# Spectral row modes kept in single precision, and added with half-array matmuls, in a two-layer convolution kernel

## The diff under test

`row_modes` is held in single precision. Its partition halves now hold the even and the odd spectral rows instead of high and low halves. ScalarE copies two channels at once and VectorE's subtraction is gone. ScalarE also copies the modes of each row pair into a small contiguous tile (`stage`, three in each period), and TensorE adds a pair with two single-precision matmuls, each on one half of the array's rows, instead of four 16-bit ones on all of them. The matmuls in `rows` are 64 output partitions and 256 columns wide instead of 128 and 512.

```diff
     rows = (H // STRIPS * strip + 2 * k - 1 + r) % H
+    rows = rows.reshape(STRIPS, 2, Q // 2, 2).transpose(3, 0, 1, 2)
...
-        cols_hi = keep("cols_hi", [P, W], F16)
-        cols_lo = keep("cols_lo", [P, W], F16)
+        cols = keep("cols", [P, W])
...
-                        done(nc.vector.tensor_copy(cols_hi[:], cols_basis[:]))
-                        tt(cols_lo[0:64], cols_basis[0:64], cols_hi[0:64], ALU.subtract)
...
-            row_modes = sb("row_modes", [P, 2, KB, C, Q + 2], F16)
+            HALF = Q // 2
+            row_modes = sb("row_modes", [P, 2, KB, C, HALF + 1])
...
+            staged = sb("staged", [P, 3, P])
...
                     def add(p, back):
-                        pe.wait_ge(edge_rows, p.b + 1)
+                        pe.wait_ge(is_staged, nth(p) + 1)
                         if not isinstance(nth(p), int) or nth(p) - back > 0:
                             pe.wait_ge(x1_ready, nth(p) - back)
+                        pe.sem_inc(pe_waits, 1)
                         for j in range(2):
-                            for basis, begin in ((cols_hi, True), (cols_lo, False)):
-                                last = nc.tensor.matmul(
-                                    area[1 if p.c % 3 == 2 else 0][:, j],
-                                    row_modes[:, p.par, :, :, ds(p.i * 12 + 2 * p.c + j, 1)].rearrange(
-                                        "p m c q -> p (m c q)"),
-                                    basis[:], start=begin, stop=not begin)
+                            half = slice(64 * j, 64 * j + 64)
+                            last = nc.tensor.matmul(
+                                area[1 if p.c % 3 == 2 else 0][:, j],
+                                staged[half, p.c % 3], cols[half], start=True, stop=True)
                         last.then_inc(add_done, 1)
-                    def rows(b, o, place, bank):
-                        pe.wait_ge(one_ready, b * C + o + 1)
-                        lhs = y_one[:, place].rearrange("p d m -> p (d m)")
-                        nc.tensor.matmul(row_banks[bank], lhs, rows_hi[:], start=True, stop=False)
-                        nc.tensor.matmul(row_banks[bank], lhs, rows_lo[:], start=False, stop=True
-                                         ).then_inc(rows_done, 1)
+                    def rows(b, g, place, bank):
+                        pe.wait_ge(one_ready, b * GROUPS + g + 1)
+                        pe.sem_inc(pe_waits, 1)
+                        for n in range(2):
+                            lhs = y_one[:, place, n]
+                            for basis, begin in ((rows_hi, True), (rows_lo, False)):
+                                for j in range(2):
+                                    last = nc.tensor.matmul(
+                                        row_banks[bank][64 * j:64 * j + 64, 2 * Q * n:2 * Q * (n + 1)], lhs,
+                                        basis[:, 2 * Q * j:2 * Q * (j + 1)], start=begin, stop=not begin)
+                        last.then_inc(rows_done, 1)
...
                             if after_rows is not None:
-                                pe.wait_ge(rows_low, after_rows)
+                                pe.wait_ge(rows_kept, after_rows)
                             add(p, 2)
...
                         if with_rows:
                             pe.wait_ge(x1_ready, nth(pair(ch, 8)) + 1)
-                            for n in range(2):
-                                rows(ch.b + 1, o + n, n, 2 + n)
+                            rows(ch.b + 1, g, ch.um - 1, 2)
...
-                    def rows(b, par, o, bank):
-                        act.wait_ge(rows_done, b * C + o + 1)
+                    def rows(b, par, g, bank):
+                        act.wait_ge(rows_done, b * GROUPS + g + 1)
                         nc.scalar.copy(
-                            row_modes[:, par, :, ds(o, 1), 0:Q].rearrange("p m c q -> p (m c) q"),
-                            row_banks[bank].rearrange("p (m q) -> p m q", m=KB)).then_inc(rows_high, 1)
-
-                    def one_channel(b, o, place):
+                            row_modes[:, par, :, ds(g * 2, 2), 0:HALF].rearrange("p m c q -> p c m q"),
+                            row_banks[bank].rearrange("p (c m q) -> p c m q", c=2, m=KB)).then_inc(rows_kept, 1)
+                    def one_group(b, g, place):
                         act.wait_ge(src_ready, b * SRC + SRC)
+                        nc.scalar.copy(y_one[:, place], y_t[:, :, ds(g * 2, 2)].rearrange("p m c -> p c m")
+                                       ).then_inc(one_ready, 1)
+                    def stage(p):
+                        if not isinstance(nth(p), int) or nth(p) > 2:
+                            act.wait_ge(add_done, nth(p) - (1 if isinstance(p.i, int) and p.c < 2 else 2))
+                        act.wait_ge(edge_rows, p.b + 1)
                         nc.scalar.copy(
-                            y_one[:, place], y_t[:, :, ds(o, 1)].rearrange("p m c -> p c m").broadcast_to([P, 2, 2 * M2])
-                        ).then_inc(one_ready, 1)
+                            staged[:, p.c % 3].rearrange("p (m c) -> p m c", m=KB),
+                            row_modes[:, p.par, :, :, ds(p.i * 6 + p.c, 1)].rearrange("p m c q -> p m (c q)")
+                            ).then_inc(is_staged, 1)
...
-                            for n in range(2):
-                                rows(ch.b + 1, 1 - ch.par, o + n, 2 + n)
+                            rows(ch.b + 1, 1 - ch.par, g, 2)
                         if not short(ch):
                             high(ch, I_, ch.b * LAST if fixed(ch) and ch.um == 0 else count(v, LAST))
-
-                    with act.Fori(0, C // BANKS) as i:
+                        for k in range(10, 13):
+                            p = pair(ch, k, has_next)
+                            if p is not None:
+                                stage(p)
...
-                    def low_rows(b, par, o, bank):
-                        dve.wait_ge(rows_high, b * C + o + 1)
-                        lo = slice(64, P)
-                        ap = row_modes[lo, par, :, ds(o, 1), 0:Q].rearrange("p m c q -> p (m c) q")
-                        nc.vector.tensor_tensor(ap, row_banks[bank][lo].rearrange("p (m q) -> p m q", m=KB), ap,
-                                                ALU.subtract).then_inc(rows_low, 1)
...
-                        if with_rows:
-                            for n in range(2):
-                                low_rows(ch.b + 1, 1 - ch.par, o + n, 2 + n)
...
-                    with dve.Fori(0, C // BANKS - 1) as i:
-                        for u in range(BANKS):
-                            low_rows(0, 0, i * BANKS + u, u)
-                            one_channel(0, i * BANKS + BANKS + u, u)
```

More of the change, by code:

```diff
@@ L342, in two_conv_layers @@
             w_max = sb("w_max", [P, 4])
-            cols_basis = sb("cols_basis", [P, W])
             rows_basis = sb("rows_basis", [P, H])
@@ L388, in _ @@
                     load_coeff(1, 1)
-                    sp.dma_start(cols_basis[:], idft_w).then_inc(bases_in, 16)
+                    sp.dma_start(cols[:], idft_w).then_inc(bases_in, 16)
                     sp.dma_start(rows_basis[:], idft_h).then_inc(bases_in, 16)
@@ L404, in _ @@
                 def _(pool):
-                    for n, t in enumerate((proj_all[:], w_group[:], cols_lo[:])):
+                    for n, t in enumerate((proj_all[:], w_group[:])):
                         if n:
@@ L490, in _ @@
                     act.wait_ge(weights_turned, 1)
-                    act.wait_ge(zeroed, 3)
+                    act.wait_ge(zeroed, 2)
                     for at, group, r_out, row in tap_blocks():
@@ L550, in phase_c_constants @@
                     def phase_c_constants():
-                        dve.wait_ge(zeroed, 3)
                         dve.wait_ge(bases_in, 32)
-                        done(nc.vector.tensor_copy(cols_hi[:], cols_basis[:]))
-                        tt(cols_lo[0:64], cols_basis[0:64], cols_hi[0:64], ALU.subtract)
                         done(nc.vector.tensor_copy(rows_hi[:], rows_basis[:]))
@@ L803, in two_conv_layers @@
             src_ready, one_ready = sem("src_ready"), sem("one_ready")
-            rows_done, rows_high, rows_low = sem("rows_done"), sem("rows_high"), sem("rows_low")
+            is_staged = sem("is_staged")
+            rows_done, rows_kept = sem("rows_done"), sem("rows_kept")
             moved, edge_rows = sem("moved"), sem("edge_rows")
@@ L808, in two_conv_layers @@
             SRC = 3
+            GROUPS = C // 2
             xv = x.rearrange("b c (q m) w -> b m c q w", m=2)
@@ L1118, in period @@
                         product_r(ch)
-                        o = ch.i * 4 + 2 * (ch.um - 1)
+                        g = ch.i * 2 + (ch.um - 1)
                         waits_rows = has_next and (not fixed(ch) or ch.um == ROWED + 1)
```

(53 more changed lines are left out.)

## What the kernel has to compute

```python
# layer 0
x_ft = rfftn(gn(x), axes=(-2, -1))
out_modes = einsum('bcij,oijc->boij', x_ft[:, :, :32, :32], proj_coeff)
x = x + irfftn(out_modes placed in the first 32 x 32 modes, s=(512, 512))
# layer 1
x = x + conv5x5(gn(x), weight)          # reflect padding
```

## Baseline

| what | value |
|---|---|
| time, median of 3 runs | 4730.06 us (4727.04 to 4731.52) |
| the profiled execution | 4726.72 us, span 4724.8 us |
| busy: PE, DVE, ACT, POOL | 4291.9, 4407.0, 2027.7, 1244.8 us |
| window 2000 to 3000 us: PE, DVE, ACT busy | 942.15, 949.47, 489.90 us |
| window 905 to 943 us (row modes of the first sample): DVE, PE, ACT busy | 34.67, 20.07, 18.64 us |
| ACT copy of one channel's row modes (L1153), median of 256 | 582 ns |
| DVE subtraction of one channel (L1286), median of 256 | 695 ns |
| two ACT copies y_one<-y_t (L1159), 128x128 | 0.74 us |
| starts of four successive matmuls of `add` (L1062) | 2306.35, 2306.56, 2306.78, 2307.00 us |
| starts of four successive matmuls of `rows` (L1072, L1073) | 2084.35, 2084.57, 2084.78, 2085.00 us |

### Its profile

One profiled execution on the slowest core, in us unless ns is written; L12 is line 12 of the kernel. 1 busy time (PEld: TensorE's weight loads), 2 busy tenths in 40 slices (PEclk: granted clock), 3 DMA queues, 4 the chain that ended last, 5 costly groups with the idle time before them and its releaser, 6 DMA issues.

```text
span 4724.8 us, 154990 instructions
## 1 busy us (share of the span) xinstructions
PE 4291.9 (91%) x59666; PEld 2402.1 (51%) x59666; DVE 4407.0 (93%) x4548; ACT 2027.7 (43%) x3246; POOL 1244.8 (26%) x535
## 2 busy tenths in 40 slices
PE   7999995379999999899999999999999999999998
PEld 3444444145554555455545554555455545555555
DVE  8898897899999999999999999999999999999998
ACT  1222221245544554455445544554455445544444
POOL 0000000033333333333333333333333333333332
PEclk9998996689999999999999999999999999999999
DMA  9898893245665566556655665566556655565665
GB/s 400 364 395 347 359 396 102 64 109 143 150 147 140 144 150 146 137 143 150 147 141 143 150 147 141 143 150 148 140 144 149 147 138 145 148 150 145 154 155 122
DMA packets 372647, 830.51 MB, mean 176 GB/s; under 512 B 70144, under 2 KB 71424, under 8 KB 339328
## 3 DMA queue, kind: packets, MB, share of 16 engines
q1 hardware_dynamic: 372352, 826.53, 62.2%
HBM read 554.66 MB, written 271.58 MB: 175 GB/s over the span
## 4 chain that ended last, share of the span: by engine, by line
DVE 43%; issue 17%; PE 6%; ACT 5%; SPq 4%; DVEq 2%; POOL 2%; DMA 2%; ACTq 1%; POOLq 0%
DVE e_ring L1333 11%; DVE x_ring L1318 10%; DVE split L1347 5%; PE acc L1048 5%; DVE y L1364 4%; DVE y L1356 4%; ACT split L1173 4%; DVE point L1338 3%; DVE row_modes L1286 3%; SPq L909 2%; POOL point L997 2%; DVE point L1342 1%; DMA x_ring<-x 1%; ACT row_modes L1153 1%; SPq L926 1%
## 5 line engine op out<-in xcount | busy, mean ns | idle before, releaser
L1048 PE MATMUL acc<-split,taps 64*64 64x512 f16 x43104 | 2596.9, 378 | 146.7 <-DVE y L1356 76.4
L1048 PEld LDWEIGHTS acc<-split,taps 64*64 64x64 f16 x43104 | 1437.0, 107 | 1152.8 <-issue 318.4
L1347 DVE SCALAR_TENSOR_TENSOR split<-point,cur,split 128x1032 f16<-128x1032 f32 (+1 forms) x872 | 1159.3, 1334 | 154.2 <-ACT split L1173 153.9
L997 POOL TENSOR_TENSOR point<-e_ring 128x1032 f32<-128x1032 f32 (+1 forms) x352 | 829.3, 2356 | 1636.6 <-DVE split L1347 1628.0
L1173 ACT ACTIVATE split<-point,cur 128x1032 f16<-128x1032 f32 (+1 forms) x872 | 968.5, 1134 | 45.3 <-PE acc L1048 25.3
L997 POOL TENSOR_TENSOR point<-x_ring 128x1032 f32<-128x1032 f32 (+1 forms) x176 | 413.7, 2350 | 1081.3 <-DVE e_ring L1333 864.9
L295 DVE BATCH_NORM_STATS2 bn<-x_pair 128x6 f32<-128x512 f32 x1024 | 620.0, 678 | 67.9 <-DMA x_pair<-x 39.5
L1318 DVE SCALAR_TENSOR_TENSOR x_ring<-area,cur,x_ring 128x1024 f32<-128x1024 f32 x520 | 649.5, 1276 | 16.8 <-DMA x_ring<-x 10.7
L1333 DVE SCALAR_TENSOR_TENSOR e_ring<-x_ring 128x2064 f32<-128x2064 f32 (+2 forms) x353 | 635.0, 1799 | 0.0
L1048 PE MATMUL acc<-split,center 64*64 64x512 f16 x8256 | 604.5, 381 | 0.0
L212 PE MATMUL z_ps<-x_pair,basis_h 128*64 128x512 f32 x2048 | 473.3, 605 | 63.8 <-DMA x_pair<-x 60.0
(11 more groups left out here) (141 smaller groups left out, 2619.1 us busy)
## 6 DMA issues: line engine op xcount, KB each, us to landing
x_ring<-x SPq DMA_DIRECT2D x2056, 128.0 KB, 2.6
x_pair<-x SPq DMA_DIRECT2D x128, 2048.0 KB, 13.6
result<-y SPq DMA_DIRECT2D x2048, 128.0 KB, 2.4
coeff_raw<-coeff_re SPq DMA_DIRECT2D x32, 128.0 KB, 2.8
coeff_raw<-coeff_im SPq DMA_DIRECT2D x32, 128.0 KB, 2.9
x_ring<-x SPq DMA_DIRECT2D x48, 64.0 KB, 2.4
modes_store<-modes_y SPq DMA_DIRECT2D x1, 2048.0 KB, 6.3
y_modes<-modes_store SPq DMA_DIRECT2D x8, 256.0 KB, 2.8
```

Of the source, the lines that this page charges most:

```text
L997: nc.gpsimd.tensor_tensor(point_of(ch, k), a, b, ALU.subtract).then_inc(pt_ready[k], 1)
L1048: last = nc.tensor.matmul(bank[2 * C * c:2 * C * (c + 1), s], lhs, split[rows, k, g_part, c, a:a + W], start=first and a == 0 and n == 0, ...
L1347: nc.vector.scalar_tensor_tensor(half(ch, k, 1), point_of(ch, k), cur[:, ch.par, GAIN:GAIN + 1], half(ch, k, 0), ALU.mult, ALU.subtract).t ...
```

## Measured

Change in run time: -2.4%.

The changed kernel took 4618.48 us (median of 4 runs, 4613.89 to 4636.18) beside 4730.79 us for the kernel before (4 runs, 4727.04 to 4747.87): a ratio of 0.9763, 95% interval 0.9728 to 0.9797, about 112 us less.

What follows compares the result with a forecast made beforehand. VectorE, busy 95%, was taken to set the third stage's pace, with TensorE at 94%. From 4730 us, 100 us in the loop and 18 us ahead of it were subtracted: 4612 us, range 4565 to 4670 us.

Steps and rivals of the forecast that it cites:

- The 1.30 us of subtraction: Third stage, 112 periods with row modes: most of VectorE's removed 1.30 us returns as a longer split (1.28 towards 2.46 us).
- The halved copy on ScalarE: Ahead of the split VectorE waits 0.72 us for: one copy of 0.58 us instead of two leaves some 0.2 us wait.
- A period becomes 20.6 us: Loop periods with row modes: 20.42 + 0.2 = 20.6 us, 0.9 us less, times 112: 100 us.
- the floor: Third stage: a period with row modes can fall no lower than one without them, 20.42 us.
- 18 us ahead of the loop: Ahead of the loop: 32 channels in 38 us become 16 groups in some 16 to 20 us, 18 us less.
- TensorE stays level: Adds on TensorE: two single-precision half-array matmuls take about 0.9 us, as four 16-bit ones do; `rows` halves, by 0.43 us.
- The slower outcome: TensorE's row halves don't overlap in single precision: each add 0.85 us more, about 4950 us; chance of slower 0.11.
- The staging copies: ScalarE in each period: three copies, about 1 us, fall where ScalarE waits for VectorE.

## Looking back

### Why the prediction was right

The forecast was 4612 us in a range of 4565 to 4670 us; 4618.48 us was measured. The main cause of the gain: VectorE sets the pace of the third stage, and the 112 periods with row modes fell by 0.71 us each, from 21.50 to 20.79 us. About two thirds of that (0.49 us) is ScalarE's copy of the new row modes, made once instead of twice ahead of a high half for which VectorE waits (0.72 us before, 0.23 us after); the smaller part (about 0.2 us) is the removed VectorE work.

- *The 1.30 us of subtraction mostly don't come back, as the split of product P behind it then overlaps GpSimd's operation and takes longer.* Right. With the subtraction alone removed from the kernel before, a period fell by 0.23 us and the kernel from 4726.15 to 4700.59 us. With the same amount of work put back alone into the changed kernel, a period rose by 0.19 us. In both the split of product P changed between 1.28 us and about 2.5 us. The cause is GpSimd's operation beside it: with that narrowed from 2.38 to 0.46 us, the split took 1.28 us in the changed kernel too. A split that begins beside the full operation ends 1.08 us after it; behind the subtraction it ended 1.30 us after it in the mean, and the difference, 0.22 us, is all that the removal can return. By the Trainium skill, page "GPSIMD Engine Reference", section "Key points", GpSimd contends with VectorE instructions that have two SBUF inputs; the split has two and grew, while `make_m` (VectorE's operation that adds a finished product into `y`), with one input in PSUM, took 1.28 us beside the same operation.
- *The halved copy on ScalarE is worth about 0.5 us.* Right: 0.72 - 0.23 = 0.49 us of wait. With the copy made twice in the changed kernel the wait was 0.93 us and the period 21.49 us.
- *A period becomes 20.6 us, 0.9 us less, 100 us in all.* The direction is right, the size was too large: 20.79 us, and the loop is 81 us shorter. The period without row modes, 20.42 us, was taken as the floor, with the 0.2 us of remaining wait added. The remaining 0.17 us were not in the sum. Most of it lies ahead of `make_m`, as these lines of a period without row modes in the kernel before show (the two splits there are of products Q and I):

```profile
2304.82 2.50 DVE L1347 SCALAR_TENSOR_TENSOR split<-point,cur,split 128x1032 f16<-128x1032 f32 x2 [0.23 <-ACT split L1173]
...
2307.24 1.28 DVE L1356 SCALAR_TENSOR_TENSOR y<-acc,unscale,triple 128x1024 f32<-128x1024 f32 x1
```

Without a wait between the two splits `make_m` starts 2.42 us after the first of them; in the changed kernel, with 0.23 us of wait between them, it starts 2.74 us after (2006.95 to 2009.69 us). The wait costs 0.32 us and not 0.2, since operations that follow each other at once start 1.2 us apart although each is recorded with 1.28. The rest shows in every other period, where GpSimd began 0.32 instead of 0.17 us after `make_m` and the split of P took 2.59 instead of 2.44 us. The term that was mis-sized is thus 112 times 0.9 us, which measured 112 times 0.71 us, 80 us.
- *18 us ahead of the loop.* Right: 19.3 us, as 16 groups replaced 32 channels. ScalarE, with two copies a group, was busy 13.07 of the 13.80 us that the groups took.
- *TensorE stays level, since two single-precision half-array matmuls overlap and cost what four 16-bit ones did.* Right. Two adds took 1.99 us (eight records) against 1.95 us for eight 16-bit matmuls on the whole array (2306.07 to 2308.02 us). The records of the adds start in pairs, 0.01 to 0.04 us apart, with 0.43 to 0.51 us from pair to pair: the two halves run side by side. The Trainium skill, page "TensorE: Matmul & The Clock Gate", section "Part 3: Packing small matmuls — row/col tiling", has matmuls on distinct row groups run concurrently; this trace agrees, in single precision and with halves of 64 rows. The slower outcome, adds in sequence, did not come about.
- *The staging copies fall where ScalarE waits.* Right in effect, at 1.06 us for three. ScalarE's idle time ahead of its operation on `triple`, ended by `make_m`, fell from 357 to 80 us over the whole kernel. TensorE waits 0.44 us for a staged tile ahead of the adds, but the product after them waits for `make_m` in any case.

That the total came within 7 us is partly luck: the loop gave 19 us less than forecast, and in the profiled pair the first stage, which the change does not touch, happened to be 11.6 us shorter. Loop and first rows alone fell by 100.5 us in that pair, and against the median of 13 later runs of the kernel before, 4726.15 us, the changed kernel is 108 us shorter.

### What to carry to other kernels

Before counting an operation's duration as gain, look at what the next operation on its engine will then overlap. Here VectorE's work on PSUM filled the time in which GpSimd's operation held up VectorE's next one; it was nearly free, and its removal returned 0.2 of 1.3 us. An engine that is 46% busy can still set the pace for a moment; look for the copy that stands in its program order ahead of the result which the limiting engine waits for. Compare periods of the loop that have the work with periods that don't: that difference bounded the gain better than busy shares did.

### What the runs showed of the hardware

Narrowing one GpSimd operation, whose result the split of P beside it doesn't use, shortened the loop by 145 us, more than the whole change did; the period with row modes fell from 20.79 to 20.00 us, and TensorE became the limit. Some of that may come from product Z's data being ready earlier; the runs don't separate it.

A copy within SBUF, with one input only, was held up too. The copies of the edge rows are made once a sample, the first time ahead of the loop and then 7 times in it, where they follow `make_m`. The first of them in the changed kernel, in the same kernel with GpSimd's operation narrowed, in the kernel before (16 bits), and in that without its subtraction (minimum, median and maximum in ns stand after the count):

```profile
L1304 DVE COPY row_modes<-row_modes x8: 226/1509/1518, 910.4 to 4061.4; 128x64 f32<-128x64 f32 x8
```

```profile
L1305 DVE COPY row_modes<-row_modes x8: 210/215/224, 911.1 to 3938.4; 128x64 f32<-128x64 f32 x8
```

```profile
L1293 DVE COPY row_modes<-row_modes x8: 185/185/196, 942.4 to 4175.4; 128x64 f16<-128x64 f16 x8
```

```profile
L1293 DVE COPY row_modes<-row_modes x8: 196/1470/1480, 942.6 to 4147.2; 128x64 f16<-128x64 f16 x8
```

The same copy of 64 elements took 226 ns ahead of the loop, where GpSimd stood idle, and 1427 to 1518 ns each of the 7 times within it, where it began 0.94 to 1.03 us into GpSimd's operation and ended 0.08 to 0.09 us behind its end. With that operation narrowed to 0.46 us it took at most 219 ns in the loop, so GpSimd's operation is the cause here as well. The precision is not: the 16-bit copy took 185 ns in the kernel before, where the subtraction had moved it behind GpSimd's operation, and 1470 ns once the subtraction was left out.
